# Earlier weights and x, later fills, and new step orders in a fused decoder layer

### Which function is being tuned?

```python
x = layernorm(x + self_attention(x))           # 16 heads of 8; Wq, Wk, Wv, Wp through binlinear
x = layernorm(x + cross_attention(x, ctx))     # ctx: 64 rows a batch, 16 heads of 8
probs = softmax(x @ router_w.T)                # 8 experts
top_w, top_idx = top_k(probs, 2); top_w = softmax(top_w)
h = silu(einsum('td,efd->tef', x, w1)); y = einsum('tef,edf->ted', h, w2) * expert_scale
x = layernorm(x + sum over the two chosen experts of top_w * y)
```

### What was edited?

SyncE now issues the four attention weights and then goes to its steps, the first `prepare_ffn` (four FFN loads) ahead of the first x. ScalarE's queue takes the cross-attention weights, the router's, and after the sign all biases and the expert scale. TensorE transposes the cross and router weights and x of batch 0 before the binarised weights, and waits for their copies at the steps that use them. GpSimd does most of its fills once the weights are binarised, and the blank rows' fills last. All five lists of steps are reordered, both ahead of, in and behind the loop; the work of a step is the same. The core of the diff:

```diff
 def order_sp(step):
-    step("load")(0), step("prepare_ffn")(0), step("prepare_ffn")(1), step("prepare_ffn")(2)
-    step("prepare_ffn")(3), step("load")(1), step("prepare_ffn")(4), step("prepare_ffn")(5)
+    step("prepare_ffn")(0), step("load")(0), step("prepare_ffn")(1), step("load")(1), step("prepare_ffn")(2)
+    step("prepare_ffn")(3), step("prepare_ffn")(4), step("prepare_ffn")(5), step("prepare_ffn")(6)
...
     for i in range(4, 15):
-        new("split_max"), blanking(step, i - 1), tile_m1(0, "fetch"), new("load_ctx"), mid("split_max_x")
-        load_later(step, i + 1), tile_m1(0, "fetch_rows"), tile_m1(1, "fetch"), tile_m1(1, "fetch_rows")
+        tile(1, "fetch_rows"), blanking(step, i - 2), new("load_ctx"), new("split_max"), tile_m1(0, "fetch")
+        mid("split_max_x"), load_later(step, i + 2), tile_m1(0, "fetch_rows"), tile_m1(1, "fetch")
 def order_pool(step):
     for i in range(4, 15):
-        tile(0, "silu", 0), tile(0, "silu", 1), old("place"), tile(1, "silu", 0), tile(1, "silu", 1)
-        tile(0, "send"), pre("bias_x"), tile(1, "send"), mid("norm_cross"), next_("split_q")
-        next_("split_k"), blanking(step, i), new("norm_self"), mid("route_weights")
+        mid("norm_self"), tile(0, "silu", 0), old("route_weights"), tile(0, "silu", 1), old("place")
+        tile(1, "silu", 0), blanking(step, i - 1), tile(1, "silu", 1), tile(0, "send"), tile(1, "send")
+        pre("bias_x"), mid("norm_cross"), next_("split_q"), next_("split_k")
 def order_act(step):
     for i in range(4, 15):
-        mid("exp", 0), tile_1(0, "finish"), mid("exp", 1), old("split_max_x"), mid("exp", 2)
-        tile_1(1, "finish"), old("exp_x", 0), mid("exp", 3), old("exp_x", 1), old("collect_x")
...
-        pre("stack_k"), mid("stack_xq")
+        old("stack_xq"), mid("exp", 0), tile_1(0, "finish"), mid("exp", 1), old("split_max_x")
+        mid("exp", 2), tile_1(1, "finish"), mid("exp", 3), old("exp_x", 0), old("exp_x", 1)
...
 def order_dve(step):
     for i in range(4, 15):
-        last("place"), old("split_xq"), new("stack_q"), last("pick"), old("maximum_x", 0)
-        old("maximum_x", 1), old("split_max_x"), tile_1(0, "finish"), new("maximum", 0), new("maximum", 1)
...
-        mid("project_out"), mid("norm_self"), mid("scale_self"), old("route_weights"), mid("project_q")
+        new("stack_q"), last("pick"), old("maximum_x", 0), old("maximum_x", 1), old("split_max_x")
+        tile_1(0, "finish"), new("maximum", 0), tile_1(1, "finish"), new("maximum", 1), new("maximum", 2)
...
+        mid("scale_self"), old("route_weights"), old("place"), mid("project_q"), mid("split_xq")
 def order_pe(step):
     for i in range(4, 15):
-        new("maximum", 2), old("exp_x", 1), old("values_x", 0), new("maximum", 3), mid("values", 1)
-        old("values_x", 1), mid("exp", 4), new("maximum", 4), old("normalize_x"), pre("project_x")
+        old("exp_x", 0), new("maximum", 2), mid("values", 1), old("exp_x", 1), mid("exp", 4)
+        new("maximum", 3), old("values_x", 0), old("values_x", 1), mid("transpose_ctx"), new("maximum", 4)
...
 # SyncE, start
     for n, w in enumerate((Wq, Wk, Wv, Wp)):
         sp.dma_start(w_raw[:, n, :], w).then_inc(s_w, 16)
-    for n, b in enumerate((bq, bk, bv, bp)):
-        sp.dma_start(b_bc[:, n, :], b.partition_broadcast(P)).then_inc(s_bias, 16)
-    for n, w in enumerate((xw_q, xw_k, xw_v)):
-        sp.dma_start(xw_raw[:, n, :], w).then_inc(s_xw, 16)
-    for n, b in enumerate((xb_q, xb_k, xb_v)):
-        sp.dma_start(xb_bc[:, n, :], b.partition_broadcast(P)).then_inc(s_bias, 16)
-    sp.dma_start(es_bc[:, :], expert_scale.partition_broadcast(P)).then_inc(s_bias, 16)
-    sp.dma_start(rw_raw[:, :], router_w).then_inc(s_rw, 16)
 # GpSimd, start
-    pool.memset(blank[:, :, :, :], 0.0).then_inc(s_zero, 1)
-    pool.memset(x2_all[:, :, :, D:ROWW], 0.0).then_inc(s_zero, 1)
-    pool.memset(x2_twin[:, :, D:ROWW], 0.0).then_inc(s_zero, 1)
-    for m in (qs, ks, kxs, xqs):
+    for m in (qs, ks):
+        pool.memset(m[:, :, MAXROW:], 0.0).then_inc(s_stack0, 1)
+    pool.wait_ge(s_bin, 12)
+    for m in (kxs, xqs):
         pool.memset(m[:, :, MAXROW:], 0.0).then_inc(s_stack0, 1)
     pool.memset(v_sb[:, :, :, :, :, :], 0.0).then_inc(s_stack0, 1)
...
     pool.wait_ge(s_stack0, 16)
+    pool.memset(blank[:, :, :, :], 0.0).then_inc(s_zero, 1)
+    pool.memset(x2_all[:, :, :, D:ROWW], 0.0).then_inc(s_zero, 1)
+    pool.memset(x2_twin[:, :, D:ROWW], 0.0).then_inc(s_zero, 1)
 # ScalarE, start
+    for n, w in enumerate((xw_q, xw_k, xw_v)):
+        act.dma_start(xw_raw[:, n, :], w).then_inc(s_xw, 16)
+    act.dma_start(rw_raw[:, :], router_w).then_inc(s_rw, 16)
     act.wait_ge(s_w, 64)
     nc.scalar.activation(w_sign[:, :, :], w_raw[:, :, :], ACT.Sign).then_inc(s_sign, 1)
+    for n, b in enumerate((bq, bk, bv, bp)):
+        act.dma_start(b_bc[:, n, :], b.partition_broadcast(P)).then_inc(s_bias, 16)
+    for n, b in enumerate((xb_q, xb_k, xb_v)):
+        act.dma_start(xb_bc[:, n, :], b.partition_broadcast(P)).then_inc(s_bias, 16)
+    act.dma_start(es_bc[:, :], expert_scale.partition_broadcast(P)).then_inc(s_bias, 16)
 # VectorE, the copies of the transposed weights
-        dve.wait_ge(s_wT_ps, n + 1)
+        dve.wait_ge(s_wT_ps, 3)
 # TensorE, start (its waits for s_wT move into project_qk, stack_k and warm_up of batch 0)
-    pe.wait_ge(s_bin, 12)
-    for n in range(4):
-        mm = nc.tensor.transpose(R[:, 0, D * n:D * n + D], w_sign[:, n, :] if n == 3 else w_raw[:, n, :], identf[:, :])
-    mm.then_inc(s_wT_ps, 1)
     pe.wait_ge(s_xw, 48)
...
-    pe.wait_ge(s_wT, 3)
+    pe.wait_ge(x_loaded[0], 16)
+    for c in range(C):
+        mm = nc.tensor.transpose(U[:, P * c:P * c + P], x_sb[:, 0, c, :], identf[:, :])
+    mm.then_inc(xT_ps, 1)
+    pe.wait_ge(s_bin, 12)
+    for n in range(4):
+        mm = nc.tensor.transpose(R[:, 0, D * n:D * n + D], w_sign[:, n, :] if n == 3 else w_raw[:, n, :], identf[:, :])
+    mm.then_inc(s_wT_ps, 1)
```

More of the change, by code:

```diff
@@ L348, in order_sp @@
+            step("fetch")(22), step("fetch_rows")(22), step("split_max_x")(15), step("blank_rows")(16)
             for j in range(TAIL[0] - 6, NT):
                 tail(step, j + 6)("fetch"), tail(step, j + 6)("fetch_rows")
-            for b in range(2, B + 6):
-                last_of(step, b - 6)("scale_ffn"), last_of(step, b - 2)("gather")
+            for b in range(14, B + 17):
+                last_of(step, b - 17)("scale_ffn"), last_of(step, b - 14)("gather")
         def order_pool(step):
-            step("split_q")(0), step("split_k")(0), step("bias_x")(0), step("bias_x")(1), step("split_k")(1)
@@ L355, in order_pool @@
[L355 to L359, removed]
+            step("split_k")(0), step("bias_x")(0), step("split_q")(0), step("split_q")(1), step("split_k")(1)
@@ L360, in order_pool @@
+            step("blank_rows")(0), step("bias_x")(1), step("split_q")(2), step("bias_x")(2), step("split_k")(2)
+            step("blank_rows")(1), step("norm_self")(0), step("norm_cross")(0), step("split_q")(3)
+            step("split_k")(3), step("norm_self")(1), step("route_weights")(0), step("place")(0)
+            step("blank_rows")(2), step("bias_x")(3), step("norm_cross")(1), step("split_q")(4), step("split_k")(4)
             for i in range(4, 15):
@@ L368, in order_pool @@
[L368 to L372, removed]
@@ L374, in order_pool @@
+            step("place")(14), step("silu")(20, 0), step("blank_rows")(16), step("send")(19), step("silu")(20, 1)
+            step("send")(20), step("norm_cross")(15), step("silu")(21, 0), step("silu")(21, 1)
+            step("route_weights")(15), step("place")(15), step("silu")(22, 0), step("silu")(22, 1), step("send")(21)
             step("send")(22)
@@ L376, in order_pool @@
                 tail(step, j)("send")
-            for b in range(-5, B):
-                last_of(step, b + 3)("norm_ffn"), last_of(step, b + 5)("mix")
+            for b in range(-6, B):
+                last_of(step, b + 4)("norm_ffn"), last_of(step, b + 6)("mix")
         def order_act(step):
-            step("project_x")(0), step("prepare_ffn")(0), step("prepare_ffn")(1), step("split_k")(0)
-            step("prepare_ffn")(2), step("split_q")(0), step("prepare_ffn")(3), step("prepare_ffn")(4)
@@ L393, in order_act @@
[L393 to L396, removed]
+            step("prepare_ffn")(0), step("project_x")(0), step("split_k")(0), step("split_q")(0)
@@ new lines, in order_act @@
+                mid("stack_context"), tile(0, "silu", 0), tile(0, "silu", 1), mid("transpose_x1"), new("split_max")
+                tile(1, "silu", 0), tile(1, "silu", 1), pre("stack_k")
+            step("stack_xq")(12), step("exp")(13, 0), step("finish")(13), step("exp")(13, 1)
+            step("split_max_x")(12), step("exp")(13, 2), step("finish")(14), step("exp")(13, 3)
+            step("exp_x")(12, 0), step("exp_x")(12, 1), step("collect_x")(12), step("exp")(13, 4)
```

(94 more changed lines are left out.)

301 lines of the change are left out of this document (125 added, 176 removed).

### What does the profiler show before the change?

One profiled execution on the slowest core, in us unless ns is written; L12 is line 12 of the kernel. 1 busy time (PEld: TensorE's weight loads), 2 busy tenths in 40 slices (PEclk: granted clock), 3 DMA queues, 4 the chain that ended last, 5 costly groups with the idle time before them and its releaser, 6 DMA issues.

```text
span 892.5 us, 17287 instructions
## 1 busy us (share of the span) xinstructions
PE 630.9 (71%) x6178; PEld 438.2 (49%) x6178; DVE 572.9 (64%) x1586; ACT 494.2 (55%) x857; POOL 345.6 (39%) x502
## 2 busy tenths in 40 slices
PE   3767767677777778787878787878786756588710
PEld 2544343434444455555564646455544444478710
DVE  4657677676857676767677766767745362555447
ACT  1453645354545666666667666665656544366537
POOL 4302041322223344444444536353533252534457
PEclk9998988787878989898989898989887795699965
DMA  5830240202030505050414232332320523488564
GB/s 118 285 135 26 85 149 21 67 10 74 1 129 1 188 2 192 20 174 30 165 42 152 65 129 74 121 112 82 115 77 11 168 79 110 151 316 294 196 183 117
DMA packets 63557, 99.69 MB, mean 112 GB/s; under 512 B 5897, under 2 KB 54161, under 8 KB 57457
## 3 DMA queue, kind: packets, MB, share of 16 engines
q1 hardware_dynamic: 58928, 89.01, 30.4%
q0 software_dynamic: 4544, 9.58, 3.0%
HBM read 58.79 MB, written 38.99 MB: 110 GB/s over the span
## 4 chain that ended last, share of the span: by engine, by line
PE 38%; DVE 30%; ACT 9%; issue 9%; DMA 7%; POOL 3%; SPq 2%; DVEq 0%; POOLq 0%; ACTq 0%
PE U L1756 7%; DVE nmx L1148 5%; PE Y L1546 5%; DVE x_nmx L1249 4%; DMA xg<-rows_dram 4%; PE R L1731 4%; PE X L1642 2%; ACT x_probs L999 2%; PE R L1480 2%; PE U L1654 2%; PE Y L1573 2%; PE R L1509 2%; PE X L1624 1%; PE X L1605 1%; PE R L1516 1%
## 5 line engine op out<-in xcount | busy, mean ns | idle before, releaser
L1148 DVE TENSOR_REDUCE nmx<-R 128x4 f32<-128x1024 f32 x128 | 156.2, 1220 | 82.0 <-PE R L1480 81.9
L965 ACT ACTIVATE probs<-R 128x1024 f32<-128x1024 f32 x128 | 131.2, 1025 | 25.7 <-PE R L1509 24.5
L903 POOL DMA_INDIRECT y_dram<-y_rows,xg x78 | 76.1, 975 | 89.1 <-DVE y_rows L1347 75.8
L839 POOL TENSOR_TENSOR cross_rs<-cross_ve,minus_half 128x2 f32<-128x2 f32 x16 | 11.5, 722 | 179.9 <-DVE cross_ve L1192 179.9
L1546 PE MATMUL Y<-probs,v_sb 128*32 128x256 f32 x1024 | 74.6, 412 | 2.3 <-ACT probs L965 2.3
L1731 PE MATMUL R<-xh,wb 128*128 128x256 f32 x248 | 71.1, 358 | 2.3 <-ACT h_hi L1039 1.1
L1480 PE MATMUL R<-kT_s,qT_s 64*128 64x256 bf16 x512 | 52.0, 283 | 22.0 <-DVE nmx L1148 21.8
L1509 PE MATMUL R<-qT_s,kT_s 64*128 64x256 bf16 x512 | 52.4, 285 | 17.4 <-ACT probs L965 15.7
L885 POOL TENSOR_TENSOR h_lo<-h_full,h_hi 128x512 fp32r<-128x512 f32 x46 | 57.6, 1272 | 11.4 <-ACT h_hi L1039 11.2
L1249 DVE TENSOR_REDUCE x_nmx<-X 128x16 f32<-128x1024 f32 x32 | 39.2, 1224 | 29.7 <-PE X L1624 29.7
L1731 PEld LDWEIGHTS R<-xh,wb 128*128 128x128 f32 x248 | 55.0, 252 | 5.8 <-issue 3.0
(11 more groups left out here) (247 smaller groups left out, 1606.6 us busy)
## 6 DMA issues: line engine op xcount, KB each, us to landing
wb<-w_table SPq DMA_DIRECT2D x39, 1024.0 KB, 5.3
rows_dram<-blank SPq DMA_DIRECT2D x17, 1088.0 KB, 6.1
w_table<-wb SPq DMA_DIRECT2D x8, 1024.0 KB, 6.5
xg<-rows_dram SPq DMA_DIRECT2D x39, 136.0 KB, 5.0
h_full<-in_L_ffn_w_dram SPq DMA_DIRECT2D x16, 256.0 KB, 4.4
x_sb<-in_x_dram SPq DMA_DIRECT2D x16, 128.0 KB, 2.3
out_dram<-x_probs SPq DMA_DIRECT2D x16, 128.0 KB, 1.8
wb<-y_dram SPq DMA_DIRECT2D x2, 896.0 KB, 9.5
```

Of the source, the lines that this page charges most:

```text
L903: pool.indirect_dma_start(out=y_dram[:, :], out_offset=bass.IndirectOffsetOnAxis(ap=xg[:, j % XSLOT, c, D:D + 1].bitcast(U32), axis=0), in ...
L965: nc.scalar.activation(probs[:, q % 2, 1024 * (n % 2):1024 * (n % 2) + 1024], R[:, 2:4, :].rearrange("p a n -> p (a n)"), ACT.Exp, scale=S ...
L1148: nc.vector.tensor_reduce(nmx[:, c, :, 2 * hg:2 * hg + 2], R[:, 0:2, :].rearrange("p a (g s) -> p a g s", g=2), AX.X, ALU.max, negate=True ...
```

### What were the times without the change?

| what | value |
|---|---|
| time, median of 3 runs | 895.14 us (893.49 to 897.33) |
| profiled execution: time, span | 894.41 us, 892.5 us |
| granted TensorE clock, mean | 0.853 |
| TensorE busy | 630.9 us, 71% |
| VectorE busy | 572.9 us, 64% |
| ScalarE busy | 494.2 us, 55% |
| GpSimd busy | 345.6 us, 39% |
| 0 to 20 us: TensorE, VectorE, GpSimd busy | 4.79, 8.83, 10.11 us |
| 700 to 850 us: TensorE, VectorE, ScalarE busy | 104.78, 72.30, 80.43 us |

### What was predicted before the run?

No single engine was taken as full (VectorE 64% busy, TensorE 71%); a chain of waits hopping between them set the time. Sum: 895.1 - 6 (start) - 2 (new orders) = about 887 us, range 877 to 896.

### Did it help?

Faster: a run takes 5.7% less time than it did.

The changed kernel takes 846.94 us (median of 4 runs, 844.39 to 849.11), beside 896.24 us for the kernel before: a ratio of 0.9432, 95% interval 0.9392 to 0.9472. The profiled execution has a span of 847.4 us, against 892.5. That is 5.7% faster, where 1% was predicted.

The account below looks back on a forecast made before the run.

Parts of the forecast that it names:

- the new start: Ahead of the loop: earlier FFN weights and a shorter binarising chain on VectorE save about 6 us, surviving to the end.
- what the lists are worth: Repeated batches: new orders move single steps by a place or two, take no work away; small gain of 2 us.
- A price of 1 us a batch: Repeated batches: reordering shifts a batch by a fortieth either way, about 1 us, or 11 us over eleven batches.
- the shift: Start: first bias addition on q and k at 14 to 16 us instead of 21.58, lasting to the end.
- the 3 to 4 us forecast: Start, VectorE: binarising chain loses its stretched step of 4.58 us, so its weights are ready about 3 to 4 us sooner.
- The way to the other side: Eleven batches: later x and earlier sends make SyncE and GpSimd wait about 1 us more each; about 900 us; slower 0.10.

### Why was the prediction wrong?

The prediction was 887 us, with a range from 877 to 896; the kernel takes 846.94. The direction was right and the size was off by 40 us, and the direction came out right by another way than the one given: 6 of the 8 us forecast were to come from the new start, which gives nothing by itself.

**The main cause of the outcome.** The profiled executions lie 45 us apart, mostly because a batch takes 39.8 instead of 42.5 us: 34.7 us over the thirteen batches between the first and the fourteenth residual of the cross-attention, where a trace can be cut. The work of a step is the same there; only the order of the steps differs. The start's code put in alone gave 896.15 us (ratio 0.9984, interval 0.9949 to 1.0018), and the new lists of SyncE and GpSimd put in alone gave 906.95 us with batches as long as before. So the shorter batches need the new lists of VectorE, ScalarE and TensorE. That is by exclusion: no run had those three alone, and it isn't shown whether they would do it without the other changes. With two GpSimd operations a batch added to the changed kernel, VectorE was as busy as before the change (388.4 against 388.6 us), and 27.3 of the 34.7 us remained. They are waiting that went away: VectorE's idle time there was 136.4 us, against 163.5 before. In the changed kernel itself VectorE waits 38.5 us for score products instead of 68.1, and 2.6 us for the cross query instead of 33.2; against that stand new waits of 23.2 us for an FFN tile's output and 17.2 us for the products that rank the routed rows. The last is partly the cross query's wait met one step sooner, as the new list has the ranking ahead of the query.

**The step that failed: what the lists are worth.** The prediction said that the new orders move single steps by a place or two, take no work away, and give about 2 us. The measured term is 34.7 us in the thirteen batches, and about all of the kernel's gain, as the new start without the new lists gave nothing. Both halves of the thought failed. An order that takes no work away shortened the waits by 22.7 us (VectorE's idle time from 163.5 to 140.8 us), and it did take busy time away: VectorE was busy 12.0 us less, some 9 of it in steps that no longer stretch. The profile before held both. VectorE sat idle 30% of those batches with four named waits that repeat in each (the score products, the cross query, the cross scores, and GpSimd's part of the norm), and three of its small steps took 0.76, 0.74 and 0.60 us beside GpSimd's, where a cast and a subtraction of the same size just ahead of the first two took 0.29 and 0.28 us. In the changed kernel these three steps took 10.2 us in the thirteen batches instead of 26.8. A price of 1 us a batch was a guess that no row backed.

**The collision.** In the kernel before, a VectorE cast and a subtraction of the context's keys started just behind GpSimd steps that split q and k, and took 0.76 and 0.74 us. In the changed kernel they took 0.28 us each: the cast ran alone, and the subtraction started 0.02 us ahead of GpSimd's step, which then took 0.80 instead of 0.67 us. The Trainium skill, page "SBUF — State Buffer", section "Who interferes with whom", says that a VectorE instruction with two inputs in SBUF contends with a GpSimd instruction that reads SBUF, and so do VectorE's copies and casts in their two-port modes, while the reducing ones do not. This case's trace agrees: the cast and the subtraction were stretched, and the maxima, which are reductions, took 1220 ns on average before and 1218 after; one that ran beside GpSimd's split at 451.40 us took 1.22 us. With two GpSimd operations added beside them in the changed kernel, the cast and the subtraction took 0.48 and 0.58 us, and the thirteen batches rose from 517.4 to 524.8 us.

**But the collision is not the main part of the gain.** With the context's steps moved out of the collision and the rest left as before, the kernel took 895.45 us (ratio 0.997, interval 0.9934 to 1.0007). VectorE was busy 8.5 us less in the thirteen batches than in another run with the old lists and the same clock, and idle 8.4 us more; both took 554.7 to 554.8 us. The other way round, with the new lists of SyncE and GpSimd in the old kernel, VectorE was busy 8.3 us more than before, and the batches took 551.8 us as before. In the changed kernel 11.8 us of VectorE work cost 7.4 us. So with the old lists of VectorE, ScalarE and TensorE, some 8 us of VectorE's work more or less did not move the batches, and what a shorter step is worth depends on the order around it.

**The start: the shift was right, its cause and its worth were not.** The first bias addition was put at 14 to 16 us and came at 18.39, instead of 21.58: 3.2 us saved, not 6. The steps towards it were partly right. VectorE's stretched step fell from 4.58 to 0.68 us, its binarised weights were ready at 8.05 us instead of 11.61, which is the 3 to 4 us forecast, and the FFN weights were issued at 2.71 us instead of 8.75, 6 us sooner. Two loads were not sized. The last small load on ScalarE's queue, the expert scale of 4 KB, was issued at 8.0 us and landed 9.8 us later, at about 17.8, and VectorE waits for it ahead of the addition. And x, issued at 4.75 us behind a megabyte of FFN weights, was used only at 12.78 us, so TensorE's product for the addition ended only at 18.26. The small load by itself would have held the addition until about 18 us: with the old lists and the new start x was used at 5.38 us, and VectorE still stood until 17.70 us for that load. The Trainium skill, page "DMA: Bandwidth & Descriptors", section "Issuing engines are not separate DMA queues", says that loads issued by several engines run on the same 16 DMA engines and that a second issuing engine saves only issue time. This case agrees: the same 4 KB load took 9.0 us to land from SyncE's queue before and 9.8 us from ScalarE's after. It was also said that everything of batch 0 hangs on this addition, so that the shift survives to the end. That failed: with the new start and the old lists the 3.3 us were 1.2 us at the first self-attention residual, 2.1 at the first cross residual and gone at the fourteenth. In the changed kernel the lead grew to 8.1 us at the first self-attention residual, which needs the new lists ahead of the loop.

**The way to the other side.** It was said that SyncE's and GpSimd's in-order programs could wait about 1 us more in each batch, with 900 us. Alone, those two lists did make the kernel slower, 906.95 us, but not there: the batches kept 42.5 us. The loss was 2.7 us ahead of them, with x 3.1 us later, and 7.4 us in the last two. In the whole change it does not show, for the other lists changed with them.

**TensorE's clock.** In the thirteen batches the granted clock rose from 0.87 to 0.90, and TensorE was busy 419.1 instead of 429.6 us. With the two GpSimd operations added it was 0.88 and 422.9 us. Four products of a tile's down projection take 0.62 us at 2.4 GHz and 1.05 us at 1.2 GHz. The clock is a share of the gain that these runs do not separate: TensorE sits idle less (98.3 instead of 122.5 us) and is granted more, and which comes first was not tried. Were all of the 10.5 us on the chain of waits, it would be under a third of the 34.7 us.

**What stays open.** Which moves within the three lists give the 27.3 us. The wait that fell most is that for the score products, which stand among the exponentials and values in TensorE's list. There TensorE now does its part of exponential 4 ahead of that of maximum 3, and the two steps of the cross values together. The one part tried without it, the context's move, gave nothing. That the exponentials' move is the cause is a guess, not shown.

### What carries over to other kernels?

In a kernel where several engines hand work to one another every few microseconds and none is full, the order of the steps is a term of its own: here VectorE was 70% busy, and new orders of the same steps came with a batch 6% shorter. Read the waits that repeat in every batch, and count them before you put a small number on a reorder. A step that is freed from a collision need not pay: here 8.5 us less of VectorE's work gave nothing in one order of steps, and 11.8 us more cost 7.4 us in another. An earlier start need not pay either: here its 3.3 us were gone by the fourteenth batch.

### What did the runs show of the hardware?

At the start of the kernel before, two VectorE steps that need 0.17 and 0.68 us took 4.66 and 4.58 us. Both ended at 9.82 us, just after the seventh of the fills that GpSimd had begun since, one right behind the other, ended at 9.79. VectorE stood through the row of them, not through one:

```profile
5.16 4.66 DVE L1084 TENSOR_SCALAR w_alpha<-w_alpha 128x4 f32<-128x4 f32 x1
...
5.23 0.52 POOL L796 MEMSET qs<- 128x512 bf16 x1
...
9.49 0.30 POOL L798 MEMSET vx_sb<- 128x256 f32 x1
```

In the changed kernel, with no fill running, the first of them is at 0.17 us:

```profile
5.53 0.17 DVE L1090 TENSOR_SCALAR w_alpha<-w_alpha 128x4 f32<-128x4 f32 x1
```
